# Two DRAM broadcasts move behind a barrier, and the attention's loads move ahead of a loop

**Profiler page.** One profiled execution on the slowest core, in us unless ns is written; L12 is line 12 of the kernel. 1 busy time (PEld: TensorE's weight loads), 2 busy tenths in 40 slices (PEclk: granted clock), 3 DMA queues, 4 the chain that ended last, 5 costly groups with the idle time before them and its releaser, 6 DMA issues.

```text
span 2925.8 us, 38476 instructions
## 1 busy us (share of the span) xinstructions
PE 2214.4 (76%) x10689; PEld 1729.8 (59%) x10690; DVE 1178.0 (40%) x3544; ACT 688.3 (24%) x1707; POOL 637.5 (22%) x849
## 2 busy tenths in 40 slices
PE   7000798999999998430788256789999999999970
PEld 6000576777777776420566134546668888888860
DVE  4000575777777776710344247841111111111112
ACT  1000233334334433100233134311111212112110
POOL 0000221222222221176444234316000101010100
PEclk9555899999999999575899677889999999999995
DMA  4745551000000000042344211113014444444413
GB/s 155 73 58 59 59 60 26 1 0 0 0 0 0 0 1 11 18 151 75 109 126 120 79 57 51 63 43 88 0 54 180 170 179 168 171 173 164 172 63 118
DMA packets 112896, 226.60 MB, mean 77 GB/s; under 512 B 22133, under 2 KB 92801, under 8 KB 104371
## 3 DMA queue, kind: packets, MB, share of 16 engines
q1 hardware_dynamic: 86176, 188.60, 24.0%
q0 software_dynamic: 26640, 37.13, 4.1%
HBM read 185.51 MB, written 66.49 MB: 86 GB/s over the span
## 4 chain that ended last, share of the span: by engine, by line
PE 39%; POOL 5%; DMA 5%; DVE 3%; issue 3%; SPq 2%; POOLq 1%; ACT 1%; PEldq 0%; PEld 0%; DVEq 0%; ACTq 0%
PE bank L889 15%; PE bank L899 7%; PE bank L681 5%; DMA arena<-expert_results 4%; PE bank L772 4%; POOL expert_rows L1149 3%; PE bank L694 3%; PE bank L787 1%; POOLq L306 1%; SPq L519 1%; ACT arena L1028 1%; PE bank L764 1%; SPq L460 1%; POOL arena L1181 1%; PE bank L554 1%
## 5 line engine op out<-in xcount | busy, mean ns | idle before, releaser
L585 PE MATMUL bank<-arena 128*125 128x384 f32 (+1 forms) x768 | 289.6, 501 | 238.3 <-POOL arena L1110 235.1
L889 PE MATMUL bank<-arena 128*128 128x256 f32 x1984 | 435.2, 380 | 0.8 <-issue 0.8
L889 PEld LDWEIGHTS bank<-arena 128*128 128x128 f32 x1984 | 375.7, 191 | 51.3 <-issue 1.2
L1653 DVE TENSOR_TENSOR arena<-bank,arena 128x256 f32<-128x256 f32 x248 | 105.4, 425 | 550.8 <-ACT arena L1061 550.8
L585 PEld LDWEIGHTS bank<-arena 128*125 128x125 f32 x768 | 132.0, 191 | 293.6 <-issue 241.7
L959 ACT ACTIVATE arena<-bank 125x125 f32<-125x125 f32 (+2 forms) x384 | 145.4, 379 | 478.8 <-PE bank L613 478.3
L622 PEld LDWEIGHTS bank<-arena 125*125 125x125 f32 x1536 | 223.4, 189 | 51.5 <-DVE normed L1334 8.5
L604 PE MATMUL bank<-arena 128*125 128x125 f32 (+2 forms) x768 | 228.4, 379 | 2.0 <-DVE arena L1318 1.6
L1116 POOL TENSOR_TENSOR arena<-arena 125x128 f32<-125x128 f32 x192 | 89.0, 463 | 630.3 <-DVE arena L1310 630.3
L899 PE MATMUL bank<-arena 128*128 128x256 f32 x992 | 219.2, 379 | 1.0 <-issue 1.0
L622 PE MATMUL bank<-arena 125*125 125x65 f32 (+1 forms) x1536 | 212.5, 261 | 6.5 <-DVE normed L1334 6.5
(11 more groups left out here) (156 smaller groups left out, 3173.2 us busy)
## 6 DMA issues: line engine op xcount, KB each, us to landing
arena<-ffn_w_dram SPq DMA_DIRECT2D x31, 2048.0 KB, 7.8
arena<-ffn_w_dram SPq DMA_DIRECT2D x31, 1024.0 KB, 4.9
expert_rows<-empty_row_dram SPq DMA_DIRECT2D x1, 14006.5 KB, 252.8
arena<-expert_rows SPq DMA_DIRECT2D x109, 128.5 KB, 2.1
arena<-expert_results SPq DMA_DIRECT2D x32, 375.0 KB
expert_rows<-empty_row_dram SPq DMA_DIRECT2D x1, 7967.0 KB, 386.3
arena<-expert_rows SPq DMA_DIRECT2D x31, 257.0 KB, 3.2
arena<-ffn_w_dram SPq DMA_DIRECT2D x1, 6144.0 KB, 23.5
```

Of the source, the lines that this page charges most:

```text
L585: m = pe.matmul(bank[(w.par + t) % 2][0:P, 0:UW], xtb[:, c, t * P:(t + 1) * P], win[:, c, bass.ds(w.hp * UW, UW)], start=(c == 0), stop=(c ...
L889: m = pe.matmul(bank[f % 2][:, q * SR:(q + 1) * SR], w(i, c, f), xsT[:, i, c, :], start=(c == 0), stop=(c == DC - 1))
```

**Timings so far.**

| what | value |
|---|---|
| time, median of 3 | 2921.36 us |
| span of the profiled execution | 2925.8 us |
| TensorE busy | 2214.4 us (76%) |
| GB/s moved, 50 to 60 us and 60 to 70 us | 276, 282 |
| GB/s moved, 300 to 400 us | 59 |
| `w_in`, `b_in`, `w_out`, tables of sines and cosines, mask | 3072, 1500, 1024, 93.8, 183.1 KB |
| the two broadcasts | 14006.5 and 7967.0 KB |
| first load of x issued | at 5.21 us |
| first broadcast (line 422) issued | at 81.70 us, 2.45 us to issue |

**Reference program.**

```python
h = _L0_tok_ref(x, W, b, alpha)          # x (8, 512, 375): a DCT over 512, 64 of its terms times W (64, 256)
h = h + _L0_attn_ref(_layernorm(h), W_in, b_in, W_out, b_out)   # 16 heads of 64, rotary tables, causal mask
h = h + _L0_ffn_ref(_layernorm(h), ...)  # 16 experts, the best 4 of each row, and a shared one
h = h + _L1_attn_ref(_layernorm(h), ...) # a scan with decay, 16 heads of 16
h = h + _L1_ffn_ref(_layernorm(h), ...)  # 8 experts, the best 2 of each row, and shared ones
```

**Patch.** The loads of the attention's weights and tables are issued before the loop over x, where they were issued after it. The two broadcasts are issued after SyncE has passed barrier 1, where they were issued before it. What is loaded and computed stays the same.

```diff
--- before.py
+++ after.py
@@ -402,16 +402,16 @@
 
             load_x(0, 0)
             load_x(1, 1)
-            with sp.Fori(1, B // 2) as bb:
-                for j in range(2):
-
-                    sp.wait_ge(s("tok_made"), (2 * bb + j - 1) * TB)
-                    load_x(2 * bb + j, j)
             sp.dma_start(win, w_in).then_inc(s("load_attn"), 16)
             sp.dma_start(bin_rows, b_in.partition_broadcast(P)).then_inc(s("load_attn"), 16)
             sp.dma_start(wout, w_out).then_inc(s("load_attn"), 16)
             sp.dma_start(cs, sincos).then_inc(s("load_attn"), 16)
             sp.dma_start(mk, mask).then_inc(s("load_attn"), 16)
+            with sp.Fori(1, B // 2) as bb:
+                for j in range(2):
+
+                    sp.wait_ge(s("tok_made"), (2 * bb + j - 1) * TB)
+                    load_x(2 * bb + j, j)
             sp.dma_start(bout_rows[:, :], b_out.partition_broadcast(P)).then_inc(s("load_rows"), 16)
             sp.dma_start(l1rows[:, :, :], l1_rows.partition_broadcast(P)).then_inc(s("load_rows"), 16)
             sp.dma_start(g0b[:, :], gate0_b.partition_broadcast(P)).then_inc(s("load_rows"), 16)
@@ -419,9 +419,9 @@
             sp.dma_start(g1w[:, :, :], gate1_w).then_inc(s("load_rows"), 16)
             sp.dma_start(dest[:, :, :], dest_in).then_inc(s("load_rows"), 16)
 
+            barrier(sp, 1)
             sp.dma_start(xs0_dram, empty_row.partition_broadcast(SLOTS0 * SR0)).then_inc(s("slots0_empty"), 16)
             sp.dma_start(xs_dram, empty_row.partition_broadcast(SLOTS * SR)).then_inc(s("slots_empty"), 16)
-            barrier(sp, 1)
             barrier(sp, 2)
 
             sp.dma_start(R0.earlier, earlier).then_inc(s("load_route0"), 16)
```

**Estimate beforehand.** It took the kernel, where the change acts, as bound by SyncE's issuing, not by any compute engine. From 2921 us it took 227 gained and added 47 given back: 2741 us, range 2715 to 2780.

**After the run.** The kernel now needs 5.6% less time.

The kernel took 2754.47 us, the median of 4 runs (2753.84 to 2756.16), against 2921.45 us (2915.18 to 2921.79) before: a ratio of 0.9443, 95% interval 0.9426 to 0.9459. That is faster by 167 us. It lies inside the stated range of 2715 to 2780 us and 13 us above the predicted 2741. The profiled execution has a span of 2754.0 us, against 2925.8.

A forecast was written before the change was run, and what follows sets the result against it.

The forecast's parts named there:

- SyncE's issue of the second broadcast sets the start of attention: At the first barrier: SyncE arrives only after issuing the second broadcast, 84.2 to 302.0 us; moving it takes that wait away.
- attention would start near 77.5 us: After the token stage: its 69.4 us end, some 5 us for x, 3 us from barrier to first matmul; 227 us gained.
- 5 us for the third block of x: Token stage: behind 7.5 MB at 0.28 MB per us the block lands at about 35 us; TensorE needed it at 30.0.
- the moved loads leave attention waiting for the token stage alone: Start of attention: with the broadcasts behind the barrier, only the token stage holds it; 6.0 MB of moved loads cost some 5 us.
- the broadcasts beside the attention would give back 47 us: In attention: another 220 us of overlap with broadcasts, at 0.22 us lost in each, costs about 47 us.
- what had been lost before, 38 us: Attention before the change: 929 matmuls took 195.5 us against 157 clean, losing 38 us in 170 us or so of overlap.
- attention at under half its pace would bring the kernel to 2935 us: Strongest way to the other side: attention slowed until 470 us, loss eats gain, about 2935 us; chance of slower 0.01.

**Why the prediction was right, and which terms were off.**

The kernel got faster because SyncE no longer holds all engines at the first barrier while it issues a broadcast. Before, that issue lasted from 84.2 to 302.0 us, and attention started at 304.5; after, attention starts at 90.4 and the issue runs beside it. The broadcasts moved alone gave 2755.7 us, the same as the full change (2754.5), and the loads moved alone 2912.5 us against about 2920. The gain comes from the broadcasts standing behind the barrier. The forecast of 2741 us came near for two reasons of different worth: this mechanism was right, and two errors of size, told below, partly cancelled.

**That SyncE's issue of the second broadcast sets the start of attention: right.** With it in front of the barrier and the loads moved, attention started at 294.8 us, 2.5 us after the issue ended (75.2 + 217.2 us). With it behind, attention no longer depended on it.

**That attention would start near 77.5 us: wrong by 13 us, the term that was mis-sized.** The prediction charged 5 us for the third block of x standing behind 7.5 MB at the full rate of 0.28 MB per us. It cost 18.0 us: a wait of 15.1 us, and 3.0 us because the next block ran at half clock (24 matmuls in 8.35 us instead of 5.37; the granted clock fell to 0.50, which is 1.2 of 2.4 GHz, while TensorE stood idle, and was back to 0.90 from 50 to 55 us and 1.00 from 55 us). The bytes were right and the rate was not. The bias row broadcast to 125 partitions, 1500 KB, moves at about 130 GB/s with the DMA share at 0.31, which is 5 of 16 engines busy, and what was issued behind it had to wait: its rows ran until 36.8 us, and the third block of x came in from 31.5 us on. With this one load put back behind the loop the block came in from 22.7 us on, the wait was gone, attention started at 75.9 us, and the kernel took 2739.2 us. The Trainium skill, "DMA: Bandwidth & Descriptors", section "Why a DMA increments its semaphore by 16 and not by 1", has the rule: a transfer uses the largest number of engines, up to 16, that divides the slowest dimension of both its sides. For 125 partitions that is 5, and the share of 0.31 agrees.

**That the moved loads leave attention waiting for the token stage alone, at a cost of some 5 us: half right.** The prediction did not split the change into its halves. Moving the loads alone took 7 us off the kernel (2912.5 us, 0.3%); on top of the moved broadcasts it gave nothing (2754.5 against 2755.7 us). The late order makes GpSimd wait for small loads until 88.9 us behind the barrier, the early order makes TensorE wait for x; both start attention between 90.4 and 90.9 us.

**That the broadcasts beside the attention would give back 47 us: right in size, 42.2 us, and partly by luck.** The loss for each us of overlap was put too high, and so was what had been lost before, 38 us. The attention took 827.7 us with no broadcast beside it, 856.4 before and 898.6 after, so it lost 28.7 us in some 170 us of overlap and 70.9 in some 385, 0.17 and 0.18 us in each, where the prediction had 0.22. It had compared with 591 matmuls in 100 us from the middle of the attention; early in it, without broadcasts, a stretch of 100 us holds 564. And the loss does not grow evenly with the overlap, as the prediction took for granted: after the change, 300 to 400 us held 352 matmuls against 589 without broadcasts, while 400 to 500 us, with the broadcasts still running until 475, held 589 against 588. The last 75 us of the overlap cost nothing that the counts show. That the two averages agree is chance.

**That attention at under half its pace would bring the kernel to 2935 us: the sum is wrong.** By the prediction's own figures, half the pace from 77.5 to 470 us loses 196 us, 158 more than the 38 counted before, and gives 2852 us. For 2935 us the pace would have to fall under a third.

**The reason for the loss, which the prediction left out.** Neither the bytes, the rate nor the duration of the broadcasts slows the attention, but how they are queued. The same rows in pieces of 128, with two pieces in flight, moved at 56 GB/s against 60 and left the attention at 826.3 us, as if there were no broadcast; the kernel took 2682.0 us, 72 less than after the change. With the whole broadcasts queued, VectorE and TensorE stood still for up to 20.6 us at places where no semaphore held them, and where they wait 2.9 us at most without broadcasts.

What they waited for is not proven, but the trace points to transfers of instructions. The attention has 48 of them in the kernel after and in the one without broadcasts. Without broadcasts TensorE never stood still for over 3 us between its matmuls; in the five kernels that had the whole broadcasts queued beside the attention it did so 29 times (8 times, 56.6 of the 70.9 us lost, after the change), and inside each of the 29 an instruction transfer landed. Where the last one was of 16 KB, in 21 of them, TensorE went on 1.2 to 1.5 us after it landed. So each long standstill had an instruction transfer landing before its end. Fetches held up by broadcast rows fit every run, but that they were held up is inferred, since the trace does not show when a transfer was asked for. It would also explain the uneven loss. The other 14 us, in shorter waits and at a granted clock of 0.81 to 0.98, were not taken apart.

The Trainium skill, "Runtime: NRT & Kernel Launch", section "Instruction fetch mechanics", says that a taken branch out of the loaded pages forces a fetch by DMA before the engine goes on; the attention is made of nested loops, and no run here shows the branch itself. The Trainium skill, "DMA: Bandwidth & Descriptors", section "Queues, rings and completion order", says that a DMA engine turns to its next queue only after a whole packet, typically of 9 to 17 descriptors and at most 64. In this trace each row of 1028 bytes is one entry, taken here as one descriptor. As an estimate by that page, at 60/16 GB/s for each engine, 9 to 17 rows are 2.5 to 4.7 us and 64 rows 17.5 us, and the 8 rows of a small piece 2.2 us. The standstills of 3.2 to 19.0 us with the whole broadcasts are of that size, but no run shows how many rows make a packet.

The sum as it came out, on the two profiled spans: -214.1 + 42.2 + 0.1 = -171.8 us, where the prediction had -227 + 47 = -180. The late start cost 13 us and the smaller loss gave back 5. The other 5 us between the forecast and the 2754.5 us measured lie between the profiled spans and the medians: the spans differ by 171.8 us, the medians by 167.0.

**What to carry to other kernels.**

- A DMA issued behind a long one can block the engine that issues it. The first broadcast took 2.45 us to issue and the second, behind its 14 MB, 217.85 us. Look at the duration of the issue itself, and put nothing that others wait for, a barrier above all, behind such a pair.
- A long transfer put beside busy loops is not free, but it can be made so: issue it in small pieces with a few in flight, and check by the matmuls per stretch, not by the DMA share.
- Time a load by what its own shape reaches. One broadcast to 125 partitions in the queue held up the block of x behind it by 15.1 us, and a load that is moved early belongs behind the loads that are needed first.

**What had not been expected of the hardware.**

- With the whole broadcasts queued, every standstill of TensorE over 3 us in the attention, 29 in five kernels, had an instruction transfer landing in it; the same 48 transfers without broadcasts went with none.
- Two pieces of 128 rows in flight kept 56 GB/s, 93% of the rate of the whole broadcasts, and the attention took 826.3 us, against 898.6 with the whole ones and 827.7 with none.
- From 70 to 80 us before the change, with the bias row's transfer to 125 partitions in the queue, 130 to 134 GB/s were moved, while stretches full of loads to 128 partitions reached 390 to 456 GB/s.
- The broadcasts moved 58 to 62 GB/s whether the DMA share read 0.19 (200 to 300 us after the change) or 0.90 (the same stretch with the broadcasts moved alone): the share does not tell how much these transfers do.
- When TensorE had stood idle for the third block of x, its granted clock was 0.50, and the next 24 matmuls took 8.35 us instead of 5.37.
